# Reordered weight loads, spread row statistics, single-bank gates and a VectorE epilogue in a fused attention and feed-forward kernel

**Trace summary.** The page is one execution under the profiler, slowest core; times in us unless marked ns, Lnnn a source line. Parts: engine busy times, 40 slices in busy tenths (PEclk is TensorE's granted clock), DMA queues, the critical chain, the costliest instruction groups (busy, mean ns, idle before and its releaser), DMA issues.

```text
span 3153.8 us, 54719 instructions; the slowest of 8 cores (3133.5 to 3153.8 us)
## 1 busy us (share of the span) xinstructions
PE 3010.2 (95%) x17696; PEld 1415.1 (45%) x17696; DVE 1714.7 (54%) x2426; ACT 1438.5 (46%) x2116; POOL 560.2 (18%) x688
## 2 busy tenths in 40 slices
PE   7899899999999999999999999999999999999997
PEld 3444344444444444444444444444444444444443
DVE  6446544477554664556735566455655467444751
ACT  3334444446444554446534465444644455444430
POOL 1000003210033002130021300312003210023006
PEclk9889999999999999999999999999999999999999
DMA  9956598565684646757556566565666655574535
GB/s 200 220 154 162 157 237 219 167 225 193 187 230 157 232 161 192 224 171 223 158 172 212 187 217 182 181 190 197 205 185 200 185 194 185 158 205 158 203 126 171
DMA packets 273312, 598.20 MB, mean 190 GB/s; under 512 B 145040, under 2 KB 145040, under 8 KB 255888
## 3 DMA queue, kind: packets, MB, share of 16 engines
q1 hardware_dynamic: 227792, 445.77, 45.4%
q0 software_dynamic: 45248, 148.93, 17.9%
HBM read 520.16 MB, written 70.25 MB: 187 GB/s over the span
## 4 chain that ended last, share of the span: by engine, by line
PE 81%; DMA 7%; issue 4%; DVE 4%; ACT 3%; POOL 1%; another core or an unknown queue 0%; SPq 0%; DVEq 0%; ACTq 0%; POOLq 0%
PE psA L411 20%; PE psB L468 17%; PE psA L481 14%; PE psB L481 14%; PE psA L598 7%; PE psB L443 5%; DMA WD<-wdT_s 3%; PE psA L549 2%; PE psA L568 2%; DMA WA<-wqT_s 1%; PE psA L579 1%; ACT PT L817 1%; DVE PT L1070 1%; DVE SQ L1123 1%; DMA WS<-guT_s 1%
## 5 line engine op out<-in xcount | busy, mean ns | idle before, releaser
L468 PE MATMUL psB<-WD,HID 128*128 128x512 f16 x2704 | 638.6, 382 | 30.4 <-DMA WD<-wdT_s 23.3
L1070 DVE TENSOR_TENSOR PT<-PT,EB 128x1024 bf16<-128x1024 bf16 x248 | 199.2, 819 | 483.2 <-ACT PT L786 482.6
L411 PE MATMUL psA<-WA,XN 128*128 128x512 f16 x1984 | 439.8, 382 | 9.2 <-DMA WA<-wkT_s 5.6
L468 PEld LDWEIGHTS psB<-WD,HID 128*128 128x128 f16 x2704 | 250.1, 98 | 318.1 <-issue 45.1
L1457 POOL TENSOR_TENSOR GB<-GB,SBS 128x512 f32<-128x512 f32 x128 | 149.0, 1164 | 971.1 <-DVE GB L1037 969.4
L786 ACT ACTIVATE PT<-psA 128x1024 bf16<-128x1024 f32 x248 | 240.3, 1021 | 148.6 <-PE psA L549 148.6
L411 PEld LDWEIGHTS psA<-WA,XN 128*128 128x128 f16 x1984 | 193.6, 98 | 249.7 <-issue 29.3
L721 ACT ACTIVATE SQ<-psA 128x512 f32<-128x512 f32 x256 | 152.9, 598 | 250.3 <-PE psA L411 234.5
L957 DVE TENSOR_REDUCE STAT<-SQ 128x8 f32<-128x512 f32 x256 | 175.0, 684 | 122.7 <-ACT SQ L721 114.6
L598 PE MATMUL psA<-WA,AOF 128*128 128x512 bf16 x1024 | 236.0, 384 | 4.6 <-DMA WA<-wo 4.6
L411 PE MATMUL psA<-XS,XN 128*128 128x512 f16 x896 | 198.0, 379 | 0.0
(11 more groups left out here) (197 smaller groups left out, 4778.2 us busy)
## 6 DMA issues: line engine op xcount, KB each, us to landing
WD<-wdT_s SPq DMA_DIRECT2D x328, 256.0 KB, 3.7
WS<-guT_s SPq DMA_DIRECT2D x56, 896.0 KB, 5.3
QF<-guT_s SPq DMA_DIRECT2D x56, 896.0 KB, 5.7
KV<-guT_s SPq DMA_DIRECT2D x56, 896.0 KB, 5.3
XE<-x POOLq DMA_DIRECT2D x128, 256.0 KB, 6.5
out<-XE POOLq DMA_DIRECT2D x128, 256.0 KB, 3.8
XE<-x POOLq DMA_DIRECT2D x60, 512.0 KB, 7.2
WA<-woT_s SPq DMA_DIRECT2D x30, 1024.0 KB, 7.6
```

The source lines that it names most:

```text
L411: i = t.matmul(bank(tc), XN[u][:, 512 * dc + 128 * tc:512 * dc + 128 * tc + 128], w[:, 512 * dc:512 * dc + 512], start=(dc == 0), stop=(dc ...
L468: i = t.matmul(bank(4 + tc), hid_at(hc, u, tc), wh_at(sp, e)[:, o:o + 512], start=(hc == 0), stop=(hc == HCN - 1))
L1070: v.tensor_tensor(PT[:, o:o + 1024], PT[:, o:o + 1024], EB[:, o:o + 1024], ALU.mult).then_inc(em_done, 1)
```

**Timings so far.**

| | before |
|---|---|
| median of 3 runs | 3361.28 us (3157.45 to 3507.36) |
| profiled execution, its own time | 3155.37 us |
| its span on the slowest core (core 4) | 3153.8 us |
| spans of the 8 cores | 3133.5 to 3153.8 us |
| mean granted TensorE clock of the cores | 0.982 to 0.992 |
| TensorE busy | 3010.2 us, 95% |
| VectorE busy | 1714.7 us, 54% |
| ScalarE busy | 1438.5 us, 46% |
| GpSimd busy | 560.2 us, 18% |

**Task.**

```
xn = layernorm(x)
q, k = l2norm(xn Wq'), l2norm(xn Wk')       # 16 heads of 64
p = softmax(q k' + alibi, window 128)
s = (p v) Wo'
h = silu(xn Wg') * (xn Wu');  g = silu(h Wd')
out = x + s * g
```

**Patch.** The loads on SyncE's queue are put in another order: from the third pair on, the fifth piece of down weights is issued right behind the k weights, the next block's first q load goes behind piece 9, and the first gate/up group of a pair behind piece 35. The statistics of the pair after next, four and four ahead of the two attentions, are now two, then one after each query block of the first attention, then two. In the first pair the tanh and the two multiplications of a gate work on one PSUM bank instead of two, the fill is 8 units in each block of the second attention and a group of four units is gone, the eight statistics of the next rows are spread, and the stores of the cast weights are in another order. In the last pair VectorE does the two closing operations in place of GpSimd, which still issues the store.

```diff
@@ constants
+def hid_n(sp, hc):
+    return HCN * (sp + 1) + hc if sp else 2 * hc
-RAW_FIRST, RAW_PROJ, RAW_MID = 8, 2, 4
-RAW_FILL = (2, 2, 1, 1, 1)
+RAW_FIRST, RAW_PROJ = 8, 2
+RAW_FILL = ((2, 2, 1, 1, 1), (2, 2, 2, 1, 1))
-RAW_STAT, RAW_ROOT, RAW_AP = (65, 80), (70, 86), (71, 88)
+RAW_STAT, RAW_ROOT, RAW_AP = (53, 54, 55, 55, 76, 77, 80, 81), (58, 84), (59, 88)
@@ TensorE
-                holder[b] = (hid_done, 2 * p + h + 1) if kind else (gt_done, 2 * p + h + 1)
+                holder[b] = (hid_done if kind else gt_done, 2 * (2 * p + h) + tt + 1)
...
-                    fill(START)
+                    fill(START // 2)
                     xn_transpose(sp, range(4, 8))
+                    fill(START // 2)
...
-                        attend(g, qb, fill, RAW_FILL if sp == 0 else FILL[qb])
-                    if g == 0:
-                        fill(RAW_MID)
+                        attend(g, qb, fill, RAW_FILL[g] if sp == 0 else FILL[qb])
@@ ScalarE, raw_half
-                if r % 4 == 1:
+                if r % 4 < 2:
...
-                    a.activation(THR, bank(4, 2), AF.Tanh, scale=HALF_G).then_inc(th_done, 1)
+                    a.activation(THR[:, 512 * tt:512 * tt + 512], bank(4 + tt), AF.Tanh, scale=HALF_G
+                                 ).then_inc(th_done, 1)
@@ VectorE, raw_half
-                    v.scalar_tensor_tensor(hid.bitcast(BF16), THR, 1.0, bank(4, 2), ALU.add, ALU.mult
-                                           ).then_inc(gt_done, 1)
+                    v.scalar_tensor_tensor(hid.bitcast(BF16), THR[:, 512 * tt:512 * tt + 512], 1.0,
+                                           bank(4 + tt), ALU.add, ALU.mult).then_inc(gt_done, 1)
...
+                    v.scalar_tensor_tensor(hid, bank(6 + tt), RAW_SCALE, hid.bitcast(BF16),
                                            ALU.mult, ALU.mult).then_inc(hid_done, 1)
@@ VectorE, down_unit
+                if sp == LAST:
...
+                    v.tensor_tensor(gb_at(tc), gb_at(tc), sbs(a_n, dh), ALU.mult).then_inc(lg_done, 1)
+                    v.wait_ge(xe_ld[tc], 16 * (4 * sp + ps + 1))
+                    v.wait_ge(lg_done, 4 * ps + tc + 1)
+                    v.tensor_tensor(xe_at(tc), gb_at(tc), xe_at(tc), ALU.add).then_inc(lx_done, 1)
@@ VectorE, a pair
                     if 1 < sp < LAST:
-                        for c in range(4 * u, 4 * u + 4):
+                        for c in range(6 * u, 6 * u + 2):
                             ln_stat(sp + 1, c)
...
+                        if 1 < sp < LAST and u == 0:
+                            ln_stat(sp + 1, 2 + qb)
@@ SyncE, stores of the first pair
-            store_gu(2)
-            store_gu(3)
-            for kind in ("v", "k", "o"):
-                store_wa(kind, 0)
-                store_wa(kind, 1)
-            for i in range(4, 10):
+            store_wa("v", 0)
+            for i in range(2, 6):
                 store_gu(i)
+            store_wa("o", 0)
+            store_wa("o", 1)
+            store_wa("v", 1)
+            store_gu(6)
+            store_gu(7)
+            store_wa("k", 0)
+            store_wa("k", 1)
+            store_gu(8)
+            store_gu(9)
@@ SyncE, a pair, first block
                 load_wa("k", g, 1)
+                if sp > 1:
+                    load_wd(sp - 1, 4)
...
-                projected("v", g, 1)
-                load_wa("q", g + 1, 0)
                 if sp == 1:
+                    projected("v", g, 1)
+                    load_wa("q", g + 1, 0)
                     for d in range(2, 12):
                         store_wd(d)
-                for e in range(24 if sp == 1 else 4, 28):
+                for e in range(24 if sp == 1 else 5, 28):
+                    if sp > 1 and e == 10:
+                        projected("v", g, 1)
+                        load_wa("q", g + 1, 0)
                     load_wd(sp - 1, e)
@@ SyncE, a pair, second block
-                if sp == 1:
-                    s.wait_ge(wd_st[6], 16 * WD_N[10][1])
-                    s.wait_ge(un_done, half_n(0, 21))
-                else:
-                    s.wait_ge(m6_done, NGRP * (sp - 1) - 2)
-                    if sp < LAST:
-                        s.wait_ge(bn_done, 16 * (sp + 1) + 14)
-                load_ws(sp, 0)
                 for e in range(28, 48):
                     load_wd(sp - 1, e)
+                    if e == 35:
...
+                        load_ws(sp, 0)
@@ GpSimd
-                elif i == 20:
+                elif i == 19:
                     load_x1(range(4, 8))
...
+                if sp < LAST:
+                    gp.wait_ge(ax_done, e)
+                else:
+                    gp.wait_ge(lx_done, n + 1)
                 gp.dma_start(quarter(out, sp, n), xe_at(n)).then_inc(out_st[n % 4], 16)
```

More of the change, by code:

```diff
@@ L374, in build_nc @@
         o2_done, d_done = mk("o2_done"), mk("d_done")
+        lg_done, lx_done = mk("lg_done"), mk("lx_done")
         sg_done, ax_done = mk("sg_done"), mk("ax_done")
@@ L457, in down_unit @@
                         if ps == 0:
-                            t.wait_ge(hid_done, HCN * sp + hc + 2)
+                            t.wait_ge(hid_done, hid_n(sp, hc + 2))
                         if (sp, e) in WH_N:
@@ L719, in norms @@
                         if at == 0 and kind == "q" and g % 2 == 0 and g > 2:
-                            a.wait_ge(hid_done, HCN * (g // 2))
+                            a.wait_ge(hid_done, hid_n(g // 2 - 1, HCN))
                         a.activation(SQ[:, sqo:sqo + 512], bank(tc), AF.Square
@@ L753, in raw_half @@
                 h = r // 4
-                if r % 4 == 1:
-                    f = 2 * p + h
+                if r % 4 < 2:
+                    tt = r % 2
+                    f2 = 2 * (2 * p + h) + tt
                     a.wait_ge(ra_done, n + 1)
-                    if f > 0:
-                        a.wait_ge(gt_done, f)
-                    a.activation(THR, bank(4, 2), AF.Tanh, scale=HALF_G).then_inc(th_done, 1)
+                    if f2 > 1:
+                        a.wait_ge(gt_done, f2 - 1)
+                    a.activation(THR[:, 512 * tt:512 * tt + 512], bank(4 + tt), AF.Tanh, scale=HALF_G
+                                 ).then_inc(th_done, 1)
                 for half in range(2):
@@ L771, in down_unit @@
                 a.wait_ge(un_done, un_n(sp, n))
-                if e > 4:
+                if sp == LAST and n >= 24:
+                    a.wait_ge(lx_done, 4 * (n // 24 - 1) + tc + 1)
+                elif e > 4:
                     a.wait_ge(ax_done, e - 4)
@@ L810, in stage @@
                 p, kind = divmod(i - 1, 2)
-                f = HCN * sp + 2 * p
+                f = hid_n(sp, 2 * p)
                 scale = U_SCALE if kind else G_SCALE
@@ L1000, in raw_half @@
                 f = 2 * p + h
[L1001 to L1006, removed]
+                o = 1024 * f + 512 * tt
+                hid = HID[:, o:o + 512]
+                if kind == 0:
+                    v.wait_ge(th_done, 2 * f + tt + 1)
+                    if f == 0 and tt == 0:
                         v.wait_ge(ln_ap, 8)
-                    if f in (16, 20):
+                    if f in (16, 20) and tt == 0:
@@ L1009, in raw_half @@
                         v.wait_ge(wa_st["k", f // 4 - 4], 16)
                         v.wait_ge(pj_done, pj_n("k", 1, 1, 3))
-                    if f == 22:
+                    if f == 22 and tt == 0:
                         v.wait_ge(ln_ap, 16)
-                    v.scalar_tensor_tensor(hid.bitcast(BF16), THR, 1.0, bank(4, 2), ALU.add, ALU.mult
-                                           ).then_inc(gt_done, 1)
[L1015 to L1019, removed]
+                    v.scalar_tensor_tensor(hid.bitcast(BF16), THR[:, 512 * tt:512 * tt + 512], 1.0,
+                                           bank(4 + tt), ALU.add, ALU.mult).then_inc(gt_done, 1)
+                else:
@@ L1020, in raw_half @@
                     v.wait_ge(ra_done, n + 1)
-                    v.wait_ge(gt_done, f + 1)
-                    v.scalar_tensor_tensor(hid, bank(6, 2), RAW_SCALE, hid.bitcast(BF16),
+                    v.wait_ge(gt_done, 2 * f + tt + 1)
+                    v.scalar_tensor_tensor(hid, bank(6 + tt), RAW_SCALE, hid.bitcast(BF16),
                                            ALU.mult, ALU.mult).then_inc(hid_done, 1)
-                    if h == 1:
-                        differences(2 * p + 1)
+                if h == 0 and tt == 0:
+                    sums(2 * p + kind)
+                elif h == 1 and tt == 1:
+                    differences(2 * p + kind)
@@ L1026, in raw_half @@
+                for at in range(8):
+                    if RAW_STAT[at] == n:
+                        second_stat(at)
                 for half in range(2):
-                    if RAW_STAT[half] <= n < RAW_STAT[half] + 4:
-                        second_stat(4 * half + n - RAW_STAT[half])
                     if n == RAW_ROOT[half]:
@@ L1035, in down_unit @@
```

(52 more changed lines are left out.)

**Forecast.** The prediction took TensorE to bound the kernel, busy 3010.2 of 3153.8 us. Its terms, 15 + 4 + 4 + 6 = 29 us off the 3157 us of the least disturbed run, gave 3128 us, range 3108 to 3154 us.

**After the run.** Change in run time: -1.4%.

The changed kernel takes 3121.24 us (median of 4 runs, 3110.92 to 3129.78). Of the four runs of the kernel before, two were disturbed (3361.28 and 3507.36 us) and are left out; the others took 3149.91 and 3157.45 us. The ratio is 0.986 with a 95% interval of 0.9818 to 0.9902: 1.4% faster, some 44 us (31 to 57), which by the 2% bound counts as the same. The bare medians, 3153.7 and 3121.2 us, lie 32 us apart.

What follows compares the result with a forecast made beforehand.

Steps and rivals of the forecast that it cites:

- Down pieces: Attention's down matmuls: moving the q load and first gate/up group behind the pieces removes 15 of 23.3 us of waits.
- the premise that nothing in the change shortens a matmul: TensorE, whole kernel: the change can only remove part of the 144 us of idle time, with no matmul made shorter.
- Statistics: VectorE at attention start: spreading four statistics in a row returns about 4 us of 24.2 us of TensorE's waits.
- First pair: First pair: single-bank gates and one unit more per attention block gain 4 us, with its share of the transposes' waits.
- the strongest risk: First pair's store order may hold back reused buffers, or later loads arrive late in every pair: some 50 us added, 3178 us.
- End: Kernel's end: two closing operations on VectorE, without GpSimd's backlog, issue the last store near 3137.7, a gain of 6 us.

Runs made afterwards that it cites:

- old loads and statistics: The changed kernel with the load order of each pair and the statistics (with their rows' loads) as before; ratio 0.994 to the kernel before.

**Why the prediction was right in part and wrong in part.**

The time forecast was 3128 us with 3108 to 3154 us; 3121.24 us was measured. The gain was put at 29 us; it is 32 us by the medians, 44 us by the ratio of 0.986, and 46 us by the median span of the cores. The time came out close partly by luck, because the errors of the four terms offset each other: two gains were put far too low (the order of loads, 15 us against 31.8 us gained in the six pairs, and the first pair, 4 us against 16.3), one was nothing (the statistics, 4 us), and one was a loss (the end on VectorE, 6 us gained forecast, 5.7 us lost).

**The main cause of the measured gain is the order of the transfers on SyncE's queue**, in the pairs and in the first pair. With the old order of loads in the pairs and all else as changed, the six pairs from the second to the last took 2267.0 us instead of 2249.0: 18.0 us, and the wait of TensorE for down weights came back from 0 to 13.6 us on the median core. With the old order of stores in the first pair alone, that pair took 375.9 us instead of 364.9: 11.0 us, with the waits for raw gate/up and output weights back. That is 29 us of the 48 us (16.3 and 31.8) gained up to the last pair. Other kernels with the same code differ by up to 11 us in the six pairs and 6 us in the first, so both figures are rough and neither sign is in doubt. Timed, each of the two kernels had a ratio of 0.9952 to the kernel before, against 0.986 with both.

**Down pieces, 15 us forecast: the mechanism was right, the size wrong.** The reasoning was that pieces of 256 KB queue behind a 1 MB load and an 896 KB load issued just before them, and 15 of the 23.3 us of waits were taken as removed. This term was mis-sized twice. All of the wait went: it was 20.4 to 27.0 us on the eight cores and is at most 0.8 us. And the clock was left out, with the premise that nothing in the change shortens a matmul: behind 32 of these waits on the eight cores the granted clock fell to 0.50, and with them gone TensorE's busy time in the six pairs fell from 2212.2 to 2204.5 us. The two together, 24.0 us of waits and 7.7 us of busy time on the median core, are as much as the 31.8 us that the six pairs gained; putting the order back cost 18.0 us of them. The Trainium skill, "DMA: Bandwidth & Descriptors", section "Queues, rings and completion order", says that on each DMA engine descriptors are consumed in ring order. The rows agree: before, pieces were issued 0.4 us behind a q load, and a matmul that needed one still waited 3.4 us.

**Statistics, about 4 us forecast: wrong.** The step was that four statistics in a row ahead of the attention hold up VectorE's multiplication of the exponentials, and so TensorE. (The other wait summed there, 11.4 us, is for the attention output divided by its row sums, and 8.8 us of it lie in the first pair, where these statistics do not run.) VectorE did idle 7.6 us there for rows, but with the statistics in fours again the six pairs took 2245.4 us against 2249.0, and TensorE's wait for those products was 9.2 us against 10.6 on the median core. Against the kernel before it did not fall either, 12.8 us before and 13.4 after on the slowest cores. So that wait is not the statistics' doing.

**First pair, 4 us forecast: 16.3 us measured; the step that failed is the reading of the stores.** They were counted as the strongest risk, since stores of v weights move ahead of gate/up groups while the DMA engines are 99% busy, and not as a gain. What counted was which buffer is wanted next: the gate/up stores went 13 to 17 us earlier, and TensorE's waits for raw gate/up weights and output weights, 15.0 us on core 1 before (6.1 + 4.5 + 4.4), were gone. A sum of these rows was not made. It would have been too high by itself: a new wait for v weights, 7.5 us on core 1, took a part back, and it is there with either order of the stores, so its cause is open. The single-bank gates, which the 4 us were given to, are worth nothing visible: on two banks the pair took 362.0 us. Some 5 us of the first pair remain, with the units moved from between the attentions into the second one and the spread first statistics as what is left; they were not tried alone. In the last part of the first pair TensorE's waits for the divided attention output on core 1 fell from 6.6 us to none, and stayed away with the gates put back, which may point to the moved units.

**End, 6 us forecast: right behind the last matmul, wrong for the last pair.** The stretch behind the last matmul fell from 20.4 to 14.1 us. What was left out is that VectorE works through its instructions in order: its two added operations of 0.69 us stand ahead of the product that frees the next PSUM bank. TensorE waited for that product 8.0 to 8.9 us on the eight cores, against 0.5 before; its clock fell to the 1.2 GHz level for some microseconds after each of the two groups of stalls; and the last pair grew by 10.9 us. With the two operations back on GpSimd the last pair took 458.0 us and the end 21.0 us, 5.7 us less than with VectorE. This part of the change is a loss.

**What stays open.** Of the 31.8 us gained in the six middle pairs, putting the loads back returned 18.0. The down unit moved behind the second half of the transposes, for which the sum had no term, gives 0.7 to 1.0 us in each of the last four of them (from the first transpose to the first projection 8.01 us before, 7.03 to 7.28 after), about 4 us over the six. The other 10 us are waits for down weights that did not come back with the old order of loads, 13.6 us where the kernel before had 24.0. What else shortened them was not isolated; the distance between neighbouring cores, below, is a candidate.

**What to carry to other kernels.**

When a queue is issued in program order, sort its transfers by when their data or their buffer is wanted, small urgent pieces first: moving two large loads behind pieces, and some stores ahead of others, was worth about 29 us here with not a byte less moved. A short wait also costs clock: price it by the matmuls that run at the lower clock behind it, and not by the wait alone. Before work moves to an engine with idle time, look at what else that engine does in the same microseconds: if it frees PSUM banks, the stalls can cost more than is saved. Here two operations of 0.69 us put ahead of it cost 12.6 us in the last pair and saved 6.9 us at the end. Price waits for data in the first stage by adding up their rows before calling a reordering a risk.

**What the runs showed of the hardware.**

With SyncE's loads in the same old order, the down matmuls of some cores wait three times as long for them as those of others. The waits go with how far apart two neighbouring cores are. The distance is the difference of the starts of the second pair, each counted from its own core's first instruction and worked out from the traces, which have no common zero: that the two cores began together is taken for granted here and not shown. The waits are the rows for down weights of each core.

| kernel, cores | apart, us | waits of the two, us |
|---|---|---|
| before, 0 and 1 | 3.1 | 25.7, 22.8 |
| before, 2 and 3 | 1.7 | 20.4, 26.4 |
| before, 4 and 5 | 6.1 | 23.3, 25.2 |
| before, 6 and 7 | 4.8 | 27.0, 23.9 |
| old loads, 6 and 7 | 3.6 | 20.4, 21.1 |
| old loads, 0 and 1 | 8.6 | 13.3, 8.0 |
| old loads, 2 and 3 | 10.9 | 16.7, 16.5 |
| old loads, 4 and 5 | 17.4 | 14.0, 11.3 |
| old loads and statistics, 2 and 3 | 3.4 | 24.4, 24.5 |
| old loads and statistics, 6 and 7 | 5.0 | 23.0, 25.5 |
| old loads and statistics, 0 and 1 | 14.2 | 13.1, 9.6 |
| old loads and statistics, 4 and 5 | 14.9 | 18.3, 11.4 |

In the last kernel the pairs that are close together take 2267.3 to 2268.4 us for the six middle pairs, the others 2248.9 to 2255.3, with nothing different in their program. The Trainium skill, "HBM Reference", section "Specifications (TRN2)", says that the two cores of a domain share its bandwidth. Bursts that coincide and slow each other would fit the rows, but no run here set the distance on purpose, so the link is one of pattern only. All neighbours of the kernel before were 1.7 to 6.1 us apart, those of the changed kernel 3.8 to 12.7 us. Whether the new first pair sets them further apart is open.

The second point is the size of the clock's share. Behind the three stalls of 4.49 us together at the end of the first quarter, the granted clock read 0.50 over 4 us, and the 26 matmuls there took 8.00 us, 308 ns each, where 26 at full clock take about 5.7 (the next 64 took 13.98 us, 218 ns each). These 4.49 us of waiting thus cost about 2.3 us more in clock, an estimate from those rows. None of the three waits was longer than 1.90 us.
